# Second layer of a decoder: recurrence with empty-state columns and sums on TensorE, and two samples in turns through the quantised layers

### What is the reference?

```python
def step(carry, kv_t):
    p, q, o = carry
    kt, vt = kv_t
    no = jnp.maximum(o, u + kt)
    A = jnp.exp(o - no)
    E = jnp.exp(u + kt - no)
    y = (A * p + E * vt) / (A * q + E)
    no2 = jnp.maximum(w + o, kt)
    A2 = jnp.exp(w + o - no2)
    E2 = jnp.exp(kt - no2)
    return ((A2 * p + E2 * vt, A2 * q + E2, no2), y)      # p, q start at 0, o at -1e38
...
def bitlinear(x, w):
    x_q = activation_quant(x)       # scale 127 / max|x| of the token, round, clip, scale back
    w_q, scale = weight_quant(w)
    out = jnp.einsum('bsd,hd->bsh', x_q, w_q)
    return out * scale
...
h = bitlinear(x, w1); h = new_gelu(h); h = bitlinear(h, w2)      # 512 -> 2048 -> 512
x = _layernorm(x + _L1_xattn_ref(16, 128, 512, w, u, x, ctx))    # k = x, v = ctx
x = _layernorm(x + _L1_ffn_ref(x, w1, w2))
```

### Which lines change?

The rows of feature chunks get one column more each (129 instead of 128): column 0 holds the empty state, so that the previous state is the same tile read one column earlier, and a chunk's start needs no reset table. ScalarE adds u and w as per-partition biases. The exponents of A and E are made from one difference d by Relu(d), Relu(-d) and one exponential with scale -1. Numerator and denominator are each summed by TensorE, which transposes their two products into the same bank; the quotient is taken after the transposes. No recurrence work is left on GpSimd. `ORDER` lets the samples alternate from the states on, and the down projection waits for one quarter of the hidden features at a time.

```diff
 PARTS = ("gate mix mixed_norm norm3 queries keys1 scores weights values turned heads output norm4 keys running exponents "
-         "differences states quotient recurrent norm5 up largest down norm6").split()
+         "differences states quotient norm5 up biggest quantise down norm6").split()
 ORDER = [(part, b) for part in PARTS[:PARTS.index("queries")] for b in range(B)]
 ORDER += [("queries", 0), ("keys1", 0), ("queries", 1), ("scores", 0), ("keys1", 1), ("scores", 1), ("weights", 0), ("weights", 1)]
-ORDER += [(part, b) for part in PARTS[PARTS.index("values"):] for b in range(B)]
+ORDER += [(part, b) for part in PARTS[PARTS.index("values"):PARTS.index("states")] for b in range(B)]
+ORDER += [("states", 0), ("quotient", 0), ("states", 1), ("norm5", 0), ("quotient", 1)]
+ORDER += [("up", 0), ("norm5", 1), ("biggest", 0), ("up", 1), ("quantise", 0), ("biggest", 1), ("down", 0), ("quantise", 1),
+          ("norm6", 0), ("down", 1), ("norm6", 1)]
...
+        T1 = T + 1
+        decay = sb("decay", [128, NC, T1])
...
-        vv = each_sb("vv", [128, D])
-        on, pn, qn = (each_sb(n, [128, D + 1]) for n in ("on", "pn", "qn"))
-        p_h = each_sb("p_h", [128, 4 * D])
+        vv, on, pn, qn = (each_sb(n, [128, NC, T1]) for n in ("vv", "on", "pn", "qn"))
+        p_h = each_sb("p_h", [128, 2 * D + 2 * NC * T1])
...
+        def kept_and_new(b):
+
+            return [p_h[b][:, 2 * D + n * NC * T1:2 * D + (n + 1) * NC * T1].rearrange("p (c t) -> p c t", c=NC) for n in range(2)]
+
+        def past_and_now(b):
+
+            return [of_hidden(p_h[b], n) for n in range(2)]
+
+        def of_chunk(ap, c):
+            return ap[:, c * T:(c + 1) * T]
...
-                yield "quotient"
-                pe.wait_ge(done.sem, done.at(0, "y"))
-                turn(k1, "wkv", kT_no[b][:])
+                yield "states"
+                def turned_sum(bank, use, parts):
+
+                    pe.wait_ge(bank.drained, bank.empty(0, use))
+                    for n, (sem, value, tile) in enumerate(parts):
+                        pe.wait_ge(sem, value)
+                        for m in range(NC):
+                            cols = slice(m * 128, (m + 1) * 128)
+                            mm = pe.matmul(bank.t[:, cols], tile[:, cols], ident[:], start=(n + m == 0), stop=(n == 1),
+                                           skip_group_check=True)
+                    mm.then_inc(bank.filled, 1)
+
+                turned_sum(k2, "den", ((scalar_did.sem, scalar_did.at(0, "now"), past_and_now(b)[1]),
+                                       (done.sem, done.at(0, "aq"), kT_no[b])))
+                turned_sum(k1, "num", ((done.sem, done.at(0, "ev"), x3T_uk[b]), (done.sem, done.at(0, "ap"), qT_before[b])))
...
-                yield "largest"
+                yield "quantise"
                 for n in range(4):
                     pe.wait_ge(done.sem, done.at(0, f"hq{n}"))
                     turn(bank[n], f"t{n}", hq(b, n))
                 yield "down"
                 for n in range(4):
                     pe.wait_ge(bank[n].drained, bank[n].read(0, f"t{n}"))
-                by_token(k0, "y", lambda c: hqT(b, c // 4)[:, c % 4 * 128:(c % 4 + 1) * 128], lambda c: W["w2q"][:, c, :], NH)
+                    for c in range(4 * n, 4 * n + 4):
+                        mm = pe.matmul(k0.t[:], hqT(b, n)[:, c % 4 * 128:(c % 4 + 1) * 128], W["w2q"][:, c, :],
+                                       start=(c == 0), stop=(c == NH - 1))
+                mm.then_inc(k0.filled, 1)
...
-                drain(k0, "kT", kk_[b][:])
+                act.wait_ge(k0.filled, k0.full(0, "kT"))
+                if b == 0:
+                    act.wait_ge(set_up, 1)
+                act.activation(current(kk_[b]), chunks(k0.t[:]), ACT.Copy).then_inc(*mine.did("kk"))
+                yield "running"
+                for c in range(NC):
+                    op = act.activation(of_chunk(x3T_uk[b][:], c), of_chunk(k0.t[:], c), ACT.Identity, bias=wu[:, c:c + 1])
+                op.then_inc(k0.drained, 1)
                 yield "exponents"
-                act.wait_ge(done.sem, done.at(0, "a2"))
-                act.activation(p_h[b][:, 2 * D:4 * D], p_h[b][:, 2 * D:4 * D], ACT.Exp).then_inc(*mine.did("expn"))
+                kept, new = kept_and_new(b)
+                act.wait_ge(done.sem, done.at(0, "zero"))
+                act.wait_ge(done.sem, done.at(0, "s"))
+                for c in range(NC):
+                    op = act.activation(kept[:, c, 1:T1], of_chunk(qT_before[b][:], c), ACT.Exp, bias=ww[:, c:c + 1])
+                op.then_inc(*mine.did("a2"))
+                act.wait_ge(done.sem, done.at(0, "e2"))
+                act.activation(current(new), chunks(heads[b][:]), ACT.Exp).then_inc(*mine.did("e2"))
                 yield "differences"
-                act.wait_ge(done.sem, done.at(0, "e"))
-                act.activation(p_h[b][:, 0:2 * D], p_h[b][:, 0:2 * D], ACT.Exp).then_inc(*mine.did("expo"))
+                past, now = past_and_now(b)
+                act.wait_ge(done.sem, done.at(0, "d"))
+                act.activation(past, kT_no[b][:], ACT.Relu)
+                act.activation(now, kT_no[b][:], ACT.Relu, scale=-1.0).then_inc(*mine.did("relu"))
+                act.wait_ge(mine.sem, mine.at(0, "relu"))
+                act.activation(p_h[b][:, 0:2 * D], p_h[b][:, 0:2 * D], ACT.Exp, scale=-1.0).then_inc(*mine.did("now"))
...
+            def tables():
+
+                for b in range(B):
+                    pool.memset(vv[b][:, :, 0:1], 0.0)
+                    pool.memset(kk_[b][:, :, 0:1], NEVER)
+                pool.memset(decay[:, :, 0:1], NEVER)
+                pool.tensor_copy(current(decay), per_feature(ww)).then_inc(set_up, 1)
...
-                yield "keys"
-                pool.wait_ge(k0.drained, k0.read(0, "kT"))
-                pool.tensor_tensor(chunks(x3T_uk[b][:]), chunks(kk_[b][:]), per_feature(wu), ALU.add).then_inc(*mine.did("uk"))
-                yield "running"
-
-                pool.wait_ge(done.sem, done.at(0, "on"))
-                pool.tensor_tensor(qT_before[b][:], on[b][:, 0:D], reset[:].rearrange("p c t -> p (c t)"), ALU.add)\
-                    .then_inc(*mine.did("before"))
-                yield "states"
-                pool.wait_ge(scalar[b].sem, scalar[b].at(0, "expo"))
-                pool.tensor_tensor(x3T_uk[b][:], of_hidden(p_h[b], 1), vv[b][:], ALU.mult).then_inc(*mine.did("ev"))
                 yield "quotient"
-                pool.wait_ge(done.sem, done.at(0, "q"))
-                pool.tensor_tensor(kk_[b][:], of_hidden(p_h[b], 0), qn[b][:, 0:D], ALU.mult).then_inc(*mine.did("aq"))
-                pool.wait_ge(mine.sem, mine.at(0, "aq"))
-                pool.tensor_tensor(kk_[b][:], kk_[b][:], of_hidden(p_h[b], 1), ALU.add).then_inc(*mine.did("den"))
-                yield "recurrent"
...
+                kept, new = kept_and_new(b)
                 if b == 0:
                     dve.wait_ge(set_up, 1)
-                before, uk, kk, no = qT_before[b][:], x3T_uk[b][:], kk_[b][:], kT_no[b][:]
-                a, e, a2, e2 = (of_hidden(p_h[b], n) for n in range(4))
-                dve.wait_ge(k0.drained, k0.read(0, "kT"))
-                dve.tensor_tensor_scan(on[b][:, 1:D + 1], wreset[:].rearrange("p c t -> p (c t)"), kk, NEVER,
-                                       ALU.add, ALU.max).then_inc(*mine.did("on"))
+                dve.wait_ge(scalar_did.sem, scalar_did.at(0, "kk"))
+                dve.tensor_tensor_scan(flat(on[b]), flat(decay), flat(kk_[b]), NEVER, ALU.add, ALU.max).then_inc(*mine.did("on"))
+                for tile in (kept, new):
+                    op = dve.memset(tile[:, :, 0:1], 0.0)
+                op.then_inc(*mine.did("zero"))
                 yield "exponents"
                 after("on")
-                dve.tensor_tensor(a2, on[b][:, 0:D], wreset[:].rearrange("p c t -> p (c t)"), ALU.add).then_inc(*mine.did("wo"))
-                dve.tensor_tensor(e2, kk, on[b][:, 1:D + 1], ALU.subtract).then_inc(*mine.did("e2"))
-                after("wo")
-                dve.tensor_tensor(a2, a2, on[b][:, 1:D + 1], ALU.subtract).then_inc(*mine.did("a2"))
+                dve.tensor_tensor(chunks(qT_before[b][:]), previous(on[b]), current(on[b]), ALU.subtract).then_inc(*mine.did("s"))
+                dve.tensor_tensor(chunks(heads[b][:]), current(kk_[b]), current(on[b]), ALU.subtract).then_inc(*mine.did("e2"))
                 yield "differences"
-                dve.wait_ge(pool_did.sem, pool_did.at(0, "before"))
-                dve.wait_ge(pool_did.sem, pool_did.at(0, "uk"))
-                dve.tensor_tensor(no, before, uk, ALU.max).then_inc(*mine.did("no"))
-                after("no")
-                dve.tensor_tensor(a, before, no, ALU.subtract).then_inc(*mine.did("a"))
-                dve.tensor_tensor(e, uk, no, ALU.subtract).then_inc(*mine.did("e"))
+                dve.wait_ge(k0.drained, k0.read(0, "kT"))
```

(102 more changed lines are left out.)

### Where does the old version spend its time?

The page is one execution under the profiler, slowest core; times in us unless marked ns, Lnnn a source line. Parts: engine busy times, 40 slices in busy tenths (PEclk is TensorE's granted clock), DMA queues, the critical chain, the costliest instruction groups (busy, mean ns, idle before and its releaser), DMA issues. The chain is left out here.

```text
span 482.7 us, 6584 instructions; the slowest of 8 cores (475.9 to 482.7 us)
## 1 busy us (share of the span) xinstructions
PE 377.9 (78%) x2372; PEld 230.7 (48%) x2372; DVE 267.5 (55%) x565; ACT 174.5 (36%) x472; POOL 116.1 (24%) x188
## 2 busy tenths in 40 slices
PE   7989999995999999999949999982597970014564
PEld 6767777662354444444416576651593730012231
DVE  0145253324685756676521577548446439996854
ACT  1423232320575656556404545311218203002430
POOL 1102111111253333253301423315500014611001
PEclk9999999998899999999995999887598875555757
DMA  7996000001999000000008937106600000000001
GB/s 191 264 314 204 0 1 0 0 2 15 291 343 328 7 1 1 0 1 1 1 0 233 313 117 203 29 25 184 213 1 1 1 0 0 1 0 1 0 0 43
DMA packets 9462, 40.20 MB, mean 83 GB/s; under 512 B 1988, under 2 KB 3160, under 8 KB 6872
## 3 DMA queue, kind: packets, MB, share of 16 engines
q1 hardware_dynamic: 8600, 39.63, 27.5%
q10 hardware_dynamic: 832, 0.17, 0.2%
HBM read 39.26 MB, written 0.53 MB: 82 GB/s over the span
## 5 line engine op out<-in xcount | busy, mean ns | idle before, releaser
L817 POOL TENSOR_SCALAR px<-px,xinv 128x512 f32<-128x512 f32 x64 | 43.2, 696 | 76.3 <-DVE xinv L738 76.3
L733 DVE TENSOR_REDUCE xmax<-xs 128x1 f32<-128x512 f32 x64 | 41.0, 683 | 26.9 <-PE xs L625 26.9
L683 ACT ACTIVATE px<-xs,xmax 128x512 f32<-128x512 f32 x64 | 43.7, 687 | 32.1 <-DVE xmax L733 32.1
L633 PEld LDWEIGHTS xt<-identf,px 128*128 128x128 f32 x256 | 28.5, 141 | 21.4 <-issue 19.4
L633 PE MATMUL xt<-identf,px 128*128 128x128 f32 x256 | 34.2, 275 | 3.8 <-ACT pT L677 3.4
L625 PE MATMUL xs<-kx,qx 64*128 64x512 f32 x128 | 31.8, 615 | 0.7 <-ACT qx L693 0.7
L648 PE MATMUL xo<-pT,vx 128*64 128x512 f32 x128 | 30.8, 604 | 0.9 <-DVE x L763 0.9
L300 PE MATMUL y<-wo,oaT 128*128 128x512 f32 x64 | 29.0, 596 | 0.8 <-DVE oaT L474 0.8
L493 POOL TENSOR_SCALAR pa<-pa,ainv 128x128 f32<-128x128 f32 x32 | 11.4, 376 | 74.8 <-DVE ainv L470 74.8
L397 ACT ACTIVATE pa<-pa,amax 128x128 f32<-128x128 f32 x32 | 12.4, 390 | 45.9 <-DVE amax L466 45.9
L89 POOL TENSOR_SCALAR rstd<-moments 128x1 f32<-128x1 f32 x10 | 3.1, 313 | 104.7 <-DVE moments L1690 104.7
(11 more groups left out here) (316 smaller groups left out, 825.5 us busy)
## 6 DMA issues: line engine op xcount, KB each, us to landing
d<-dram_d_in SPq DMA_DIRECT2D x2, 4096.0 KB, 30.2
w_rows<-dram_w_in SPq DMA_DIRECT2D x8, 1024.0 KB, 6.8
wo<-dram_wo_in SPq DMA_DIRECT2D x1, 3072.0 KB, 29.6
wo<-dram_wo_in SPq DMA_DIRECT2D x2, 1024.0 KB, 15.9
rows<-dram_rows_in SPq DMA_DIRECT2D x1, 1280.0 KB, 26.6
early_square<-dram_agg_in SPq DMA_DIRECT2D x1, 1024.0 KB, 7.6
gate<-dram_gate_in SPq DMA_DIRECT2D x1, 1024.0 KB, 22.6
early_square<-dram_bc_in SPq DMA_DIRECT2D x1, 1024.0 KB, 12.0
```

The source lines that it names most:

```text
L633: mm = pe.transpose(xt[e].t[:, m * 128:(m + 1) * 128], px[:, t % 4, e, m * 128:(m + 1) * 128], ident[:])
L683: act.activation(px[:, t % 4, e, :], bank.t[:], ACT.Exp, bias=xmax[:, t % 4, e:e + 1], accum_out=xsum[:, t % 4, e:e + 1]).then_inc(bank.dr ...
L733: dve.tensor_reduce(xmax[:, t % 4, e:e + 1], bank.t[:], X, ALU.max, negate=True).then_inc(x_max[e], 1)
L817: pool.tensor_scalar(tile, tile, xinv[:, t % 4, e:e + 1], 1.0, ALU.mult, ALU.mult).then_inc(x_norm[e], 1)
```

### How long did it take before?

| what | value |
|---|---|
| device time, median of 3 runs | 486.34 us (486.06 to 503.12) |
| profiled execution: device time / span of the slowest core | 484.69 us / 482.7 us |
| cores' spans, granted clock | 475.9 to 482.7 us, 0.871 to 0.891 |
| busy: PE, DVE, ACT, POOL | 377.9, 267.5, 174.5, 116.1 us |
| busy DVE, last seven slices of 12.1 us, tenths | 9 9 9 6 8 5 4 |
| ScalarE activation 128x128 (L1582), 128x512 (L677), mean | 388 ns, 596 ns |
| VectorE copy of 128x512 (L743), mean | 690 ns |
| granted TensorE clock, last ten slices of 12.1 us, tenths | 8 8 7 5 5 5 5 7 5 7 |

### Faster or slower?

The kernel now needs 3.1% less time.

| what | before | changed |
|---|---|---|
| device time | 486.06, 486.34 us | 469.90, 470.89, 472.37 us |
| ratio, 95% interval | | 0.969 (0.963 to 0.975) |
| profiled execution: device time / span of the slowest core | 484.69 / 482.7 us | 470.89 / 468.9 us |
| busy DVE, POOL | 267.5, 116.1 us | 255.8, 98.8 us |

By the medians the changed kernel is 15.3 us faster (the interval stands for 12 to 18 us); the two profiled executions differ by 13.8 us. It is 82.41 us before and 69.35 after, 13.06 us less.

The account below looks back on a forecast made before the run. VectorE was taken to bound both changed parts, with VectorE and TensorE waiting for each other in the quantised layers. The last eviction near 467 instead of 476 us took 9 us off 486.3, so 477.5 us, range 472 to 484.

Parts of the forecast that it names:

- Beside GpSimd VectorE is slow: Recurrence: a VectorE scan takes 2.22 us beside GpSimd, 1.23 before it starts; six scans lose about 0.9 us each.
- The walk through the recurrence: VectorE's operations summed by duration: 8.3 us per sample to the last product, against 12.9; sample 1's bounded input 5.5 us earlier.
- 6 us per burst of 16: Quantised layers: TensorE takes 6 us per 16 matmuls, where 32 took 9.26, as more may run at the lower clock.
- a wait of about 3.5 for down 0: Quantised layers: after sample 1's largest value, VectorE waits about 3.5 us for sample 0's down projection.
- The other side: Both parts: ScalarE's chain and VectorE's fixed order leave VectorE waiting, every burst at half clock; 490 us, no separate chance given.

### Why was the prediction right in direction and too small in size?

**Main cause.** VectorE stopped being slowed by GpSimd. In the changed kernel with five wide operations per sample put back on GpSimd, whose results nobody reads, the stretch from the first running maximum to the last output took 78.5 us instead of 69.4. That is 9.2 us, where the change had made the stretch 13.1 us shorter. VectorE ran the same 55 instructions in 44.8 us of busy time against 34.8, and rested less. Moving the old kernel's five operations per sample to VectorE, with no other edit, already gained 3.2 us, though VectorE had ten instructions more.

**The ledger.** From 82.4 us before: GpSimd's operations to VectorE -3.2; the rest of the new recurrence (fewer products on VectorE, biases on ScalarE, sums on TensorE, not separated from one another) -7.1; the new order -0.3; the quarters, that is the down projection starting with one quarter of the hidden features at a time, on top of it -2.4; that is 69.4. Taken by itself, ahead of the new recurrence, the order with the quarters gained nothing (82.4 us).

**Beside GpSimd VectorE is slow: right, mis-sized.** The forecast took 0.9 us off each of six scans, 5.4 us. In the kernel before five of the six scans were slowed, by 4.5 us together, and four products as well, from 0.7 us to between 1.6 and 1.75 us each, by 4.1 us together. The Trainium skill, "SBUF — State Buffer", section "Who interferes with whom", says that "A DVE instruction with two SBUF inputs contends with a GpSimd instruction that reads SBUF": the traces agree, for scans and products alike.

**The walk through the recurrence: right.** The forecast had sample 0's bounded input (the rounded input of its quantised layers) 27.4 us and sample 1's 38.4 us after the first running maximum, with a stall of 2 us for ScalarE. Measured on the slowest core: 26.8 and 38.0 us, and a stall of 1.59. A walk instruction by instruction with the undisturbed durations held this part to under a microsecond, although the share named for the scans alone was too small.

**The step that failed: "6 us per burst of 16", and with it "a wait of about 3.5 for down 0".** A burst is the 16 matmuls of one sample's up or down projection. The quantised part was forecast at 31 us, from sample 1's bounded input to the end of the last down projection, and took 27.3. Three bursts stand on its path: sample 1's up projection and both down projections. The forecast had 18 us for them; they took 5.64, 3.62 and 5.79 us on the slowest core, 15.05 together, and VectorE waited 0.74 us for the first down projection instead of 3.5. The remaining 0.7 us is for the most part the start of the last burst, 0.5 us behind VectorE's last rounding where the forecast had 1.

6 us is what the first burst of each pair takes in the old kernel, where both samples' bursts stood behind one another. On its slowest core the first one of the down projection took 6.0 us and the second, right behind it, 3.62:

```profile
core 6: us, PE busy (x) PEld busy (x) DVE busy (x) ACT busy (x) POOL busy (x), PEclk, DMA share, GB/s
466.54:472.50 5.96, 5.96 (x19) 2.32 (x18) 0.00 (x0) 0.60 (x1) 0.00 (x0) 0.60 0.00 0
472.38:476.00 3.62, 3.61 (x17) 1.47 (x15) 2.31 (x4) 0.00 (x0) 0.61 (x2) 1.00 0.00 0
```

Once the order parted them, the forecast gave every burst the length of a first one. In the changed kernel sample 0's two bursts on core 0, and the same two on core 1:

```profile
core 0: us, PE busy (x) PEld busy (x) DVE busy (x) ACT busy (x) POOL busy (x), PEclk, DMA share, GB/s
424.76:428.39 3.63, 3.62 (x16) 1.48 (x16) 3.49 (x3) 1.24 (x1) 0.00 (x0) 1.00 0.00 0
446.40:450.02 3.62, 3.62 (x19) 1.47 (x16) 2.77 (x9) 0.60 (x1) 0.00 (x0) 1.00 0.02 5
core 1: us, PE busy (x) PEld busy (x) DVE busy (x) ACT busy (x) POOL busy (x), PEclk, DMA share, GB/s
421.05:426.42 5.37, 5.37 (x16) 1.93 (x16) 5.05 (x7) 1.67 (x2) 0.74 (x2) 0.67 0.00 0
441.46:446.76 5.30, 5.30 (x19) 1.91 (x16) 2.77 (x9) 0.60 (x1) 0.00 (x0) 0.68 0.01 3
```

On core 0 TensorE had been at work shortly before both: the transposes that sum numerator and denominator ahead of the up projection, the other sample's up projection and transposes ahead of the down projection. But core 1 did the same work ahead of them and ran them at a lower granted clock, and so did core 7; why stays open. There VectorE waited 2.43 us for the first down projection, and sample 1's bursts were shorter in return (5.08 and 4.68 us): the three bursts of the path took 15.06 us together, and the part 27.2.

**The quarters: missed.** The forecast gave them no term. With the down projection waiting for all four parts again the stretch grew by 2.4 us. TensorE paused 1.27 and 0.89 us ahead of the two bursts of the down projection, and sample 0's then took 4.9 to 5.0 us where it had taken 3.62 on six of eight cores. That the pause brought the lower clock was not tested by itself; on cores 1 and 7 of the changed kernel the burst was as long without one.

**The order, the two samples taking turns: worth next to nothing, which the forecast did not see.** It had some 3 us less in the quantised part (31 for 34). Without the quarters the turns do shorten that part by 3.1 us (33.0 to 29.9), but sample 0's evictions (VectorE's reads of its finished up projection, 2.7 us) stand ahead of sample 1's bounded input and bring that 2.9 us later: 0.3 us remain of the stretch. With the old recurrence the input even came 7.4 us later: besides the evictions each quotient then waited 1.21 us for its own transposes, and a GpSimd operation reached the rounding of sample 0 (1.35 us against 0.49).

**The other side** (all bursts at half clock, VectorE waiting in both parts, 490 us) did not come. On cores 1 and 7 no burst ran at the full clock, but they took 4.7 to 5.4 us each, not 6, and the part was no longer than on the other cores.

**The total.** The time fell to 471 us, just under the range of 472 to 484. Of the 6.6 us between 477.5 and 470.9 on the slowest core, 3.7 lie in the quantised part, 3.0 of them in the three bursts; 0.3 in the recurrence and 0.8 in the slowest core's earlier start, which no part of the change explains; and 1.7 come from taking the gain off 486.3 us, where the profiled execution of the old kernel, from whose rows the walk was made, took 484.7. (9 us off 486.3 is 477.3, so the forecast's 477.5 has 0.2 us of rounding.)

### What carries over to other kernels?

When VectorE walks the path with scans or two-input operations from SBUF, price every wide GpSimd operation beside it at what it adds there (here 0.9 us each), not only at what it saves: doing it on VectorE (0.6 us) was cheaper. Letting two samples take turns moves waits about; here it earned its keep only when a hand-over inside the turn (the copy ahead of the down projection) was cut up too. A length of a TensorE burst, read where bursts stand behind one another, doesn't hold once the order parts them: price it from rows at both levels of the clock, and put the difference into the range.

### What did the runs show of the hardware that was not expected?

- Beside a GpSimd operation, a product of VectorE with both inputs in SBUF grew from 0.68 us to between 1.66 and 1.77 us and a scan from 1.23 to 2.18; a rounding with one input (TENSOR_SCALAR) from 0.49 to 1.35 us; a maximum (TENSOR_REDUCE) stayed at 0.69 us inside a GpSimd operation of 1.48 us. The same section of the Trainium skill page "SBUF — State Buffer" has `tensor_reduce` never contending on trn2 and `tensor_scalar` able to: both rows agree.
- GpSimd pays as well: of its 128x512 products put back beside VectorE one took 1.26 us, and three in a row 5.54 us. The one of 1.26 us began 0.03 us ahead of a scan, and there the scan took 2.33 us.
- The same burst of the same kernel ran at the full granted clock on six cores (3.62 us) and at 0.68 on two (5.30 us) in one execution.
- A scan over 516 columns with the empty ones took 1.23 us, as one over 512 did before.
